# Attention and mixture-of-experts layer: TensorE's work in cycles of three slots, values five tiles behind, new order in front and at the end

### What does this kernel compute?

```python
x = x + xattn(layernorm(x), ctx, ctx, mask)     # softmax(q k / sqrt(128) + mask * -1e9) v, then Wo
n = layernorm(x)
gate = l2norm(n @ Wp.T) @ l2norm(sim).T / temperature
comb = softmax over the two largest gates, zero for the other six experts
h = gelu(n @ W1[e] + b1[e])                      # for all eight experts
x = x + sum_e comb[e] * (h @ W2[e] + b2[e])
```

### Which lines change?

TensorE's cycle is three slots instead of two: values on every third slot (three tiles, five tiles behind instead of six), feed-forward units on slots that leave a remainder of 1 by 3, after the score tile, with the misc steps around them. In front, the shift's three parts are made from PSUM and stored one by one, the step goes ahead of mask tile 1, one more mask load is issued early, and the four stores of the last key parts go from GpSimd's queue to ScalarE's. At the end `judge` and "verdict" stand ahead of the last eight feed-forward units, and the wait for the last output store stands behind the reading of the verdict.

```diff
-UP_SLOTS = [19, 19, 21, 21, 23, 23, 25, 25]
-GELU_SLOTS = [26, 54]
+UP_SLOTS = [22, 22, 25, 25, 28, 28, 31, 31]
+GELU_SLOTS = [32, 54]
-CHOOSE_SLOTS = [21, 22]
+CHOOSE_SLOTS = [23, 24]
-COMBINE_SLOT = 25
-MIXED_SLOTS = [29, 29, 31, 31, 33, 33, 35, 35, 37, 37, 39, 39, 41, 43, 45, 47]
-DOWN_SLOTS = [57, 57, 59, 59, 61, 61, 63, 63]
+COMBINE_SLOT = 26
+MIXED_SLOTS = [34, 34, 34, 37, 37, 37, 40, 40, 43, 43, 43, 46, 46, 46, 49, 49]
+DOWN_SLOTS = [59, 59, 62, 62, 65, 65, 66, 66]
-FILL = {("kT", 3): 2, ("maskT", 0): 2, ("maskT", 1): 6, ("shift", 0): 4, ("maskT", 2): 8}
-AHEAD = 6
+FILL = {("kT", 3): 4, ("maskT", 0): 8, ("shift", 0): 2, ("v", 0): 2, ("maskT", 1): 2, ("maskT", 2): 6}
+AHEAD = 5
...
     before = [
...
-              ("kT", 0, 1), ("ctxT", 0, 3), ("kT", 0, 2), ("kT", 0, 3), ("maskT", 0, 0), ("maskT", 0, 1), ("shift", 0, 0),
-              ("v", 0, 0), ("maskT", 0, 2)]
+              ("kT", 0, 1), ("ctxT", 0, 3), ("kT", 0, 2), ("kT", 0, 3), ("maskT", 0, 0), ("shift", 0, 0), ("v", 0, 0),
+              ("maskT", 0, 1), ("maskT", 0, 2)]
...
-            for g in range(0, B * SLOTS, 2):
+            for g in (g for g in range(B * SLOTS) if g % SLOTS % 3 == 0):
...
             # sync queue
-                load_mask(0, 0, 1)
+                load_mask(0, 0, 2)
...
-                load_mask(0, 1, 3)
+                load_mask(0, 2, 3)
...
-                sp.dma_start(out[B - 1].rearrange("(t p) d -> p t d", p=P), xs[:, (B - 1) * TT:, :]).then_inc(out_done, 16)
-                sp.wait_ge(out_done, 16 * B)
+                sp.dma_start(out[B - 1].rearrange("(t p) d -> p t d", p=P), xs[:, (B - 1) * TT:, :]).then_inc(last_out, 16)
...
             # stack_last_parts: from GpSimd's program to ScalarE's
...
             # TensorE and VectorE
-                        if b == 0 or slot % 2 == 0:
+                        if b == 0 or slot % 3 != 1:
                             for step in at_slot[b, slot]:
                                 misc_step(*step)
...
-                        if b > 0 and slot % 2 == 1:
+                        if b > 0 and slot % 3 == 1:
                             for step in at_slot[b, slot]:
                                 misc_step(*step)
...
             # TensorE, behind the last slot
                 for unit in mixed[2:] + last_half:
+                    if unit == last_half[0]:
+                        misc_step(len(steps) - 1, *steps[-1])
                     ffn_unit(B - 1, unit)
-
-                misc_step(len(steps) - 1, *steps[-1])
...
             # VectorE, behind the last slot
+                    if steps[n][0] == "b2":
+                        judge()
...
                 for unit in mixed + last_half:
+                    if unit == last_half[0]:
+                        misc_step(len(steps) - 1, *steps[-1])
                     take_unit(B - 1, unit)
-
-                judge()
-                misc_step(len(steps) - 1, *steps[-1])
...
         redo = nc.values_load(verdict[0:1, 0:1], min_val=0, max_val=1)
...
+            def _(sp):
+                sp.wait_ge(last_out, 16)
```

More of the change, by code:

```diff
@@ L94, in layer @@
                    (29, "simT", 0, 0), (31, "WpT", 0, 0), (33, "WpSim", 0, 0)]
[L95 to L100, removed]
+    during = [(1, "maskT", 0, 5), (2, "maskT", 0, 6), (4, "v", 0, 1), (7, "v", 0, 2), (8, "v", 0, 3), (8, "oT", -1, 3),
+              (10, "ctxT", 1, 0), (10, "onT", -1, 0), (11, "ctxT", 1, 1), (13, "wo", -1, 0), (14, "ctxT", 1, 2),
+              (14, "ctxT", 1, 3), (16, "kT", 1, 0), (17, "kT", 1, 1), (19, "xnT", -1, 0), (20, "gate", -1, 0),
+              (20, "kT", 1, 2), (22, "oT", 0, 0), (23, "kT", 1, 3), (29, "combT", -1, 0), (32, "b2", -1, 0),
+              (34, "shift", 1, 0), (35, "oT", 0, 1), (43, "maskT", 1, 0), (44, "maskT", 1, 1), (46, "maskT", 1, 2),
+              (47, "oT", 0, 2), (49, "maskT", 1, 3), (50, "maskT", 1, 4), (51, "v", 1, 0)]
     after = [("oT", B - 1, 3), ("onT", B - 1, 0), ("wo", B - 1, 0), ("xnT", B - 1, 0), ("gate", B - 1, 0),
@@ L253, in used_before @@
             return n - 1
+        last_out = ctx.enter_context(nc.semaphore("last_out"))
         def attempt(ctx, exact):
@@ L302, in attempt @@
             ctx_in = [sem(f"ctx_in{i}") for i in range(NK4)]
-            q_out, qrest_out, k2_in, bias_in = sem("q_out"), sem("qrest_out"), sem("k2_in"), sem("bias_in")
+            q_out, qrest_out, bias_in = sem("q_out"), sem("qrest_out"), sem("bias_in")
             mask_in = [sem(f"mask_in{i}") for i in range(MB)]
@@ L348, in attempt @@
             fine_ready = sem("fine_ready")
-            top_scored, top_masked = sem("top_scored"), sem("top_masked")
-            top_turned, top_reduced = sem("top_turned"), sem("top_reduced")
-            top_spread, top_back, top_taken = sem("top_spread"), sem("top_back"), sem("top_taken")
+            if exact:
+                top_scored, top_masked = sem("top_scored"), sem("top_masked")
+                top_turned, top_reduced = sem("top_turned"), sem("top_reduced")
+                top_spread, top_back, top_taken = sem("top_spread"), sem("top_back"), sem("top_taken")
             block = ctx.enter_context(nc.Block())
@@ L437, in place_shift @@
                 def place_shift(b):
-                    sp.wait_ge(shift_ready, b + 1)
+                    if b > 0:
+                        sp.wait_ge(shift_ready, PARTS + b)
                     for i in range(PARTS):
+                        if b == 0:
+                            sp.wait_ge(shift_ready, i + 1)
                         sp.dma_start(qstack[i:i + RT + 1:RT, b], shift_part[i][:, :]).then_inc(shift_in, 16)
@@ L479, in _ @@
                                      xs[:, (b - 1) * TT:b * TT, :]).then_inc(out_done, 16)
+                sp.wait_ge(out_done, 16 * (B - 1))
                 sp.wait_ge(result_ready, B)
-                sp.dma_start(out[B - 1].rearrange("(t p) d -> p t d", p=P), xs[:, (B - 1) * TT:, :]).then_inc(out_done, 16)
-                sp.wait_ge(out_done, 16 * B)
+                sp.dma_start(out[B - 1].rearrange("(t p) d -> p t d", p=P), xs[:, (B - 1) * TT:, :]).then_inc(last_out, 16)
+                if exact:
+                    sp.wait_ge(last_out, 16 * 2)
             @block.gpsimd
@@ L527, in send_first @@
                             pool.dma_start(*query_rows(0, 1, kp, a)).then_inc(qs_in[0], 16)
[L529 to L536, removed]
                 def send_rest():
@@ L558, in split_keys @@
                     if b == 1:
-                        pool.wait_ge(k2_in, 16 * HG)
+                        pool.wait_ge(ks_in[0], 16 * KDMAS)
                     link(nc.gpsimd.tensor_copy(kpart[0][:, :], kT[:, :]))
@@ L590, in _ @@
                 send_first()
-                stack_last_parts()
                 pool.wait_ge(ve_ready, 2)
@@ L733, in stacked @@
                 def stacked(b, hg):
-                    pe.wait_ge(ks_in[hg], 16 * (KDMAS * (b + 1) - (HG if hg == 0 else 0)))
+                    pe.wait_ge(ks_in[hg], 16 * KDMAS * (b + 1))
                     if hg == 0:
@@ L738, in stacked @@
                             keep_busy(3)
-                        pe.wait_ge(k2_in, 16 * HG)
                         pe.wait_ge(ones_in, 16 * 2)
@@ L949, in misc_step, with stack_last_parts @@
                             act.wait_ge(sq_done, b * TT + t + 1)
+                def stack_last_parts():
+                    act.wait_ge(ksplit_done, 1)
+                    for head in range(HG):
+                        pair, a = head // 2, head % 2
+                        row = RT * a + ROW0[PARTS - 1]
+                        act.dma_start(kstack[row:row + HD, pair, :],
+                                       kpart[PARTS - 1][head * HD:(head + 1) * HD, :]).then_inc(ks_in[0], 16)
                 def exps(g):
@@ L974, in gelu @@
                     nc.scalar.activation(layer_e, layer_e, ACT.Gelu).then_inc(gelu_done, 1)
+                if exact:
+                    act.wait_ge(last_out, 16)
                 act.dma_start(xs[:, 0:TT, :], x[0].rearrange("(t p) d -> p t d", p=P)).then_inc(x0_in, 16)
@@ L985, in _ @@
                     misc_step(n, kind, b, i)
+                    if kind == "maskT" and i == 0:
+                        stack_last_parts()
                 for b in range(B):
@@ L1117, in misc_step @@
                     elif kind == "shift":
-                        if b > 0:
-                            dve.wait_ge(shift_in, 16 * PARTS * b)
+                        if b == 0:
+                            if exact:
+                                nc.vector.memset(shift[:, :], 0.0).then_inc(dve_took, 1)
+                                dve.wait_ge(dve_took, by_vector[n])
+                                whole = shift[:, :]
+                            else:
+                                whole = misc[0:H, 0:S]
+                            nc.vector.tensor_copy(shift_part[0][:, :], whole).then_inc(shift_ready, 1)
+                            dve.wait_ge(shift_ready, 1)
```

(24 more changed lines are left out.)

### What did one profiled run look like?

The page is one execution under the profiler, slowest core; times in us unless marked ns, Lnnn a source line. Parts: engine busy times, 40 slices in busy tenths (PEclk is TensorE's granted clock), DMA queues, the critical chain, the costliest instruction groups (busy, mean ns, idle before and its releaser), DMA issues.

```text
span 446.3 us, 9686 instructions
## 1 busy us (share of the span) xinstructions
PE 392.3 (88%) x3772; PEld 227.2 (51%) x3772; DVE 360.8 (81%) x593; ACT 314.5 (70%) x405; POOL 81.1 (18%) x156
## 2 busy tenths in 40 slices
PE   6697988589878999998999999999989999988893
PEld 5473323134333555654664555645635565466783
DVE  3767898989789799997988899988899988946332
ACT  2526786669757889777977898688976996865350
POOL 6432035191000011910001205600001000001000
PEclk9998996889899999999999999999989999999998
DMA  6655379804536000044352000134300000000000
GB/s 154 181 136 130 76 239 312 156 2 107 110 65 159 7 2 1 1 111 104 62 119 67 1 1 2 39 84 70 64 14 1 1 1 1 3 0 13 0 1 17
DMA packets 25543, 29.22 MB, mean 65 GB/s; under 512 B 4247, under 2 KB 19597, under 8 KB 25493
## 3 DMA queue, kind: packets, MB, share of 16 engines
q1 hardware_dynamic: 23408, 24.99, 23.4%
q0 software_dynamic: 1616, 3.35, 3.4%
q10 hardware_dynamic: 468, 0.21, 0.2%
HBM read 16.61 MB, written 1.84 MB: 41 GB/s over the span
## 4 chain that ended last, share of the span: by engine, by line
PE 62%; DVE 21%; issue 7%; ACT 3%; SPq 3%; DMA 3%; DVEq 0%; ACTq 0%
PE pv L805 16%; DVE tiles L1248 13%; PE ffn L836 12%; PE ffn L826 10%; PE score L754 10%; PE misc L665 2%; DMA mask_nat<-in_mask_Bx1xSxS_ff_dram 2%; PE misc L681 2%; PE pv L844 2%; PE misc L672 2%; ACT tiles L954 1%; SPq L449 1%; PE misc L659 1%; DVE kmax L1072 1%; DVE xs L1334 1%
## 5 line engine op out<-in xcount | busy, mean ns | idle before, releaser
L1248 DVE TENSOR_TENSOR tiles<-score,maskT 128x1024 f32<-128x1024 f32 (+1 forms) x208 | 248.8, 1218 | 23.9 <-PE score L754 20.6
L954 ACT ACTIVATE tiles<-tiles 128x1024 f32<-128x1024 f32 (+1 forms) x208 | 209.0, 1051 | 19.6 <-DVE tiles L1248 18.4
L805 PE MATMUL pv<-tiles,vals 128*9 128x256 f32 (+1 forms) x1664 | 115.0, 396 | 0.9 <-DVE osum L1308 0.8
L754 PE MATMUL score<-qstack,kstack 51*128 51x256 bf16 (+1 forms) x832 | 84.0, 284 | 14.1 <-DVE tiles L1248 14.1
L754 PEld LDWEIGHTS score<-qstack,kstack 51*128 51x128 bf16 (+1 forms) x832 | 25.2, 97 | 83.3 <-issue 44.6
L836 PE MATMUL ffn<-w,hid 128*128 128x128 f32 x512 | 64.7, 279 | 2.1 <-DVE xs L1334 1.3
L826 PE MATMUL ffn<-xn2T,w 128*128 128x256 f32 x256 | 64.3, 390 | 0.5 <-DVE xs L1334 0.5
L836 PEld LDWEIGHTS ffn<-w,hid 128*128 128x128 f32 x512 | 59.8, 192 | 6.8 <-issue 3.3
L805 PEld LDWEIGHTS pv<-tiles,vals 128*9 128x9 f32 (+1 forms) x1664 | 36.1, 91 | 48.5 <-issue 22.6
L826 PEld LDWEIGHTS ffn<-xn2T,w 128*128 128x128 f32 x256 | 45.3, 190 | 11.9 <-issue 3.9
L963 ACT ACTIVATE hid<-ffn,bias_cols 128x256 f32<-128x256 f32 x64 | 26.7, 468 | 31.1 <-PE ffn L826 29.8
(11 more groups left out here) (186 smaller groups left out, 289.0 us busy)
## 6 DMA issues: line engine op xcount, KB each, us to landing
mask_nat<-in_mask_Bx1xSxS_ff_dram SPq DMA_DIRECT2D x24, 256.0 KB, 4.0
kstack<-kpart SPq DMA_DIRECT2D x64, 75.0 KB
kstack<-kpart SPq DMA_DIRECT2D x64, 50.0 KB
ctx_nat<-in_ctx_dram SPq DMA_DIRECT2D x12, 256.0 KB, 3.7
w<-in_L_ffn_W_dram SPq DMA_DIRECT2D x1, 2048.0 KB, 11.6
kstack<-kpart SPq DMA_DIRECT2D x60, 25.0 KB
q_three<-hid POOLq DMA_DIRECT2D x4, 192.0 KB, 6.2
qstack<-q_three POOLq DMA_DIRECT2D x2, 288.0 KB, 8.3
```

The source lines that it names most:

```text
L754: last = nc.tensor.matmul(to[0:k, a * BANK + j * S:a * BANK + (j + 1) * S], kstack[rt, pair, ch * P:ch * P + k], qstack[rt, b, pair], star ...
L805: last = nc.tensor.matmul(pv[32 * j:32 * j + HD + 1, 0:S], vals[0:k, ch, 4 * hg + j, :], tiles[0:k, g % NB, at:at + S], start=(ch == 0), s ...
L954: nc.scalar.activation(tiles[0:k, g % NB, :], tiles[0:k, g % NB, :], ACT.Exp).then_inc(exp_done, 1)
L1248: return nc.vector.tensor_tensor(tiles[0:k, buffer, :].rearrange("p (h s) -> p h s", h=4), scores[0:k, :].rearrange("p (h s) -> p h s", h= ...
```

### What were the times without the change?

| | before |
|---|---|
| median of 3 runs | 453.01 us (452.06 to 454.5) |
| the profiled execution's own time | 448.35 us |
| its span | 446.3 us |
| mean granted TensorE clock | 0.963 of full speed |
| busy: TensorE matmul | 392.3 us (88%) |
| busy: VectorE | 360.8 us (81%) |
| busy: ScalarE | 314.5 us (70%) |
| busy: GpSimd | 81.1 us (18%) |
| first score matmul starts | 30.4 us |
| last feed-forward result is added | 438.95 us, for 0.35 us |

### Did it help?

The kernel now needs 6.3% more time.

The changed kernel takes 479.91 us (median of 4 runs, 476.13 to 482.97), against 453.48 us for the kernel before on the same chip: 1.0627 times as long, with a 95% interval of 1.0572 to 1.0681. It is slower by 26 us, where 8 us less was forecast.

The account below looks back on a forecast made before the run. The prediction took TensorE to set the pace by a small margin, with VectorE at 90% the next limit. Its terms summed as 453.0 - 5 - 1.6 - 1.8 = 444.6 us; it forecast 444.5 us, between 436 and 451.

Parts of the forecast that it names:

- fewer changes of kind: Slots of batches 1 to 3: three groups of each kind become two per six slots, 8 us less, counted as 5 us.
- TensorE sets the pace: Slots with feed-forward work: TensorE busy 85.6 of 90 us, VectorE 80.6; gains usable until VectorE, at 90%, becomes the limit.
- The other side named beforehand: Three units and misc steps hold TensorE over 3 us; VectorE runs dry, 51 cycles cost 15 us, about 460 us; slower 0.10.
- the front gives 1.6 us: Before the first score: shift's matmul goes ahead of mask tile 1, gaining 2.2 us less 0.6 us of transposes: 1.6 us.
- the end gives 1.8 us: Kernel's end: verdict moved ahead, output's landing overlaps the exit, b2 addition delayed about 0.4 us; 1.8 us saved.

### Why was the prediction wrong?

The prediction was 444.5 us, 8.5 us less than before; measured were 479.91 us, 26 us more than the 453.48 us of the kernel before on that chip.

**The main cause.** The cycle of three slots, as a whole, makes TensorE wait for the engines that empty its PSUM buffers. With the cycle put back and the new front and end kept, the kernel took 448.17 us, 0.9941 of before (0.9900 to 0.9982); against the whole change's 1.0627 the cycle costs about 31 us. In batches 1 to 3 of the profiled executions TensorE's idle time rose from 16.9 us to 43.1 us, which is 26.2 us of the 29.5 us lost there: 13.1 us more ahead of misc steps (transposes, projections, mask tiles), which have one PSUM bank, 9.2 us more ahead of scores, which have two buffers, and 3.4 us more ahead of feed-forward units. In these traces TensorE's matmuls run in program order, so only what stands between two steps that wait for another engine covers the wait.

**Step: fewer changes of kind save 0.31 us for six slots, 8 us in all, of which 5 us count.** The saving is there, but smaller. With the values alone in threes TensorE's busy time in batch 2, at full clock in both kernels, fell from 90.11 us to 88.84 us (columns: stretch, length, PE, PEld, DVE, ACT, POOL, clock, DMA share, GB/s; first before, then values in threes):

```profile
209.26:304.63 95.37, 90.11 (x921) 52.49 (x919) 84.69 (x131) 78.19 (x101) 17.13 (x35) 1.00 0.22 48
218.47:316.53 98.06, 88.84 (x921) 54.30 (x918) 84.19 (x132) 77.65 (x101) 17.07 (x35) 1.00 0.21 46
```

In the changed kernel the work of batches 1 to 3 would at full clock be about 5 us less, 253.4 to 248.4 us (an estimate: every busy moment weighed by its granted clock). The 8 us counted too many groups of units: as units do not fill all slots, their groups in batches 1 to 3 fell from 50 to 38, by 12 and not by 26 (one for every six slots). The step that failed and made the loss is the silent one beside this: that the waits which the old order covered would stay covered. The small groups were taken for overhead; they were also the work that hid the waits. With the values alone in threes the kernel took 464.84 us, 1.0321 of before: a score stood directly behind a score 52 times instead of 2 in batches 1 to 3, and the wait for a score buffer grew from 14.1 us to 24.9 us over the span.

**Step: TensorE sets the pace, busy 85.6 of 90 us, and VectorE has 10% to spare.** The shares were right, but a TensorE that is 95% busy and a VectorE that is 90% busy had next to no slack to absorb a different rhythm. With each in turn waiting for the other, both lost about 8 us in the same 90 us window. On VectorE a copy out of the misc bank, 0.41 us long, stood behind a mask addition of 1.22 us, and TensorE's next misc step waited 2.25 us for it. The Trainium skill, page "TensorE: Matmul & The Clock Gate", table at its head, says that the queues of ScalarE and VectorE are strict first in, first out. The trace agrees: that copy began as the addition ended, 1.7 us after the step that makes its input had ended.

**The other side named beforehand** was that VectorE runs dry while units and misc steps hold TensorE for 3 us, 15 us in all. VectorE did run dry: its waits for scores went from 20.6 us to 44.2 us, or from 17.9 us to 34.3 us without the wait for the first score of all. But the reason was another. TensorE was not held by long blocks; it stood still itself. With values in threes and the misc steps in their old slots, units in threes or in twos made no difference (477.52 us and 475.16 us). And the size was too small by half: 29.5 us over the 51 cycles of three slots is 0.58 us each, where 0.3 us was assumed.

**The clock was left out.** In batches 1 to 3 the granted clock fell from 0.99 to 0.95: TensorE stood at its 1.2 GHz level for 30.7 us, 6.7 us before. It was busy 3.3 us longer there in spite of the saving above, so the low clock cost about 8 us more than before (an estimate, by the same weighing). In a stretch of batch 2 where three misc steps stood in a row TensorE first idled 3.4 of 5.4 us; in the 3.3 us that followed it was granted 0.50, its 1.2 GHz level, and a projection that takes 1.02 us at full clock took 2.07 us:

```profile
267.93:271.20 3.27, 3.27 (x14) 1.07 (x18) 0.64 (x2) 1.10 (x2) 0.69 (x1) 0.50 0.00 0
```

The Trainium skill, page "TensorE: Matmul & The Clock Gate", Part 1, states that the engine is throttled unless its recent activity releases it; the trace agrees, with half clock behind the idle.

**Step: the front gives 1.6 us.** The shift's matmul did start sooner, at 20.4 us instead of 22.2 us with the new front and end alone, but the first score came at 30.23 us instead of 30.37 us, so this term was 0.1 us in these traces. The path was wrong: TensorE waited, for 0.1 us, until a store of key parts landed at 27.39 us, and then ran 24 filler matmuls up to the first score. In the changed kernel, with the same front, that store landed at nearly the same time, but TensorE had idled for 3.5 us ahead of it, and the same fillers ran at the 1.2 GHz level, so that the first score came 2.5 us later than in the kernel before. The fillers' rows (columns as above), first with the new front and end alone, then in the changed kernel:

```profile
27.39:30.23 2.84, 2.84 (x24) 2.72 (x24) 0.00 (x0) 0.00 (x0) 0.00 (x0) 1.00 0.90 263
27.44:32.84 5.40, 5.40 (x25) 5.17 (x26) 0.00 (x0) 0.00 (x0) 0.00 (x0) 0.50 0.74 201
```

**Step: the end gives 1.8 us.** From the last feed-forward addition to the end it was 7.0 us before, and 6.0 us in the changed kernel and with the new front and end alone: 1.0 us. Direction right, size half. By the medians the new front and end together saved 2.6 us (0.8 to 4.5 us by the interval), which allows both the 1.1 us of the traces and the 3.4 us of the prediction.

**What stays open.** No one of the three lists (values, misc steps, units) carries the loss. Units alone in the new slots took 1.0698 of before, about 31 us more; values alone in threes 464.84 us (1.0321); and with values put back to twos in the changed kernel it stayed at 484.05 us, with misc steps put back in their old slots at 480.87 us, with them always ahead of the score, so that none stood directly behind another, at 475.06 us (1.0545), with misc steps and units put back to their old slots, but by the rule of three, at 475.16 us (1.0498). The old order is a fit of three lists to one period of two slots: values on even slots, units on odd ones, misc steps around the units. Each mixture of periods lost 14 us or more. A count of separate blocks of values and units in batches 1 to 3 parts the kernels (128 in the two that lost nothing, 89 to 98 in those that mix or use threes), but it is not shown to be the cause: with one tile of values on every slot the idle ahead of scores and misc steps fell from 38.7 us to 20.1 us, and yet the kernel took 498.94 us, since the values then waited for VectorE's copy of their sums and for ScalarE's exp (24.5 us of idle ahead of values, 1.1 us in the changed kernel), and TensorE's values took 138.9 us instead of 114.5 us. How the 26 us share out among the lists is not settled.

### What carries over to other kernels?

Before work on an in-order engine is grouped to save switching, list the steps that wait for another engine and what stands between them: a saving of 0.12 us for a group is worth nothing if that group covered a wait of 1 to 2 us. Count buffers against the longest run of such steps: with one misc bank, three misc steps in a row stopped TensorE for 3.4 us here. Measure each of the interleaved streams by itself as well as all together: the new slots of the feed-forward units, harmless on paper, cost about 31 us alone, but with values in threes and the misc steps in their old slots the kernel took 480.87 us with them and 475.16 us with the units in their old slots. The costs of the parts do not add up.

### What did the runs show of the hardware that was not expected?

Where the granted clock was the same, the same stretch repeated to a few hundredths of a microsecond: batch 2 took 95.37 us in the kernel before and 95.36 us with the new front and end alone, at a clock of 1.00 in both, and batch 3 took 85.16 us and 85.11 us, at 0.98 in both. Where it was not, the same work took longer: batch 1 took 93.09 us at 0.98 and 95.56 us at 0.95, with 8.2 and 8.1 us of TensorE idle, so the difference is TensorE's busy time. In front, too, a low clock came behind idle time: 24 filler matmuls took 2.84 us at 1.00 with the new front and end alone, and 5.40 us at 0.50 behind 3.5 us of idle in the changed kernel, and with the same front code the first mask addition started at 30.7 us in one and 33.4 us in the other. TensorE's busy time rose with its idle time: in batches 1 to 3 it was 256.74 us at a granted clock of 0.99 in the kernel before, and 264.54 us at 0.95 with values in threes and the units and misc steps in their old slots, for the same matmuls.
